# Attention on one Trainium2 core: weighted sums in three passes, output projection summed in PSUM, group loop written out

**Trace summary.** The page is one execution under the profiler, slowest core; times in us unless marked ns, Lnnn a source line. Parts: engine busy times, 40 slices in busy tenths (PEclk is TensorE's granted clock), DMA queues, the critical chain, the costliest instruction groups (busy, mean ns, idle before and its releaser), DMA issues.

```text
span 1841.0 us, 34837 instructions
## 1 busy us (share of the span) xinstructions
PE 1549.8 (84%) x10304; PEld 1425.3 (77%) x10304; DVE 1024.2 (56%) x3416; ACT 778.4 (42%) x2213; POOL 563.5 (31%) x836
## 2 busy tenths in 40 slices
PE   4419993999999999999999999999999995499900
PEld 4419992889888888888888888888888994499900
DVE  4636664455555456555555555655555554766623
ACT  1205553444444444444444444444444443265500
POOL 2764102222323232332333233233232222100076
PEclk9999996999999999999999999999999997699955
DMA  4445443000000000000000000000000002344344
GB/s 160 160 140 176 138 124 137 13 12 2 12 13 10 16 19 6 24 13 12 18 8 24 7 19 15 10 24 13 12 15 10 1 10 96 122 127 127 109 135 142
DMA packets 68865, 102.82 MB, mean 56 GB/s; under 512 B 8912, under 2 KB 56400, under 8 KB 68688
## 3 DMA queue, kind: packets, MB, share of 16 engines
q1 hardware_dynamic: 35664, 43.90, 7.9%
q0 software_dynamic: 13440, 37.77, 6.3%
q10 hardware_dynamic: 19584, 18.88, 3.0%
HBM read 58.57 MB, written 41.94 MB: 55 GB/s over the span
## 4 chain that ended last, share of the span: by engine, by line
PE 47%; issue 18%; POOL 12%; DVE 4%; ACT 1%; DMA 1%; POOLq 0%; DVEq 0%; SPq 0%; ACTq 0%
PE bank L334 10%; PE bank L336 10%; PE bank L335 10%; POOL area L1177 5%; PE bank L470 4%; PE bank L488 3%; PE bank L477 3%; POOL area L1162 3%; POOL stage_plain L1162 3%; PE bank L469 2%; PE bank L489 2%; PE bank L381 1%; DVE bnst L791 1%; PE bank L409 1%; POOL rstd L1145 1%
## 5 line engine op out<-in xcount | busy, mean ns | idle before, releaser
L1177 POOL TENSOR_TENSOR area<-area,rsum 128x128 f32<-128x128 f32 (+1 forms) x512 | 248.5, 506 | 789.5 <-DVE rsum L996 789.3
L596 ACT ACTIVATE area<-bank 128x512 f32<-128x512 f32 (+1 forms) x528 | 282.9, 538 | 436.6 <-PE bank L336 222.9
L334 PE MATMUL bank<-stage_w,xhi 128*128 128x256 f32 (+2 forms) x1088 | 354.5, 326 | 0.1
L686 ACT ACTIVATE area<-area,nmax 128x128 f32<-128x128 f32 (+1 forms) x512 | 228.8, 448 | 276.2 <-DVE nmax L990 276.0
L1002 DVE COPY area<-bank 128x384 f32<-128x384 f32 x256 | 142.5, 557 | 320.6 <-PE bank L477 320.4
L336 PE MATMUL bank<-stage_w,xlo 128*128 128x256 f32 (+2 forms) x1088 | 320.4, 294 | 0.0
L335 PE MATMUL bank<-stage_w,xhi 128*128 128x256 f32 (+2 forms) x1088 | 319.8, 294 | 0.0
L990 DVE CUSTOM_DVE_ANT_0 area<-bank,mask 128x128 f32<-128x128 f32 (+1 forms) x512 | 162.8, 355 | 157.5 <-PE bank L470 154.1
L334 PE MATMUL bank<-xhi,qk 128*128 128x512 f32 x512 | 214.0, 418 | 21.0 <-issue 14.7
L334 PEld LDWEIGHTS bank<-stage_w,xhi 128*128 128x128 f32 (+1 forms) x1088 | 207.9, 191 | 1.9 <-issue 1.6
L335 PEld LDWEIGHTS bank<-stage_w,xhi 128*128 128x128 f32 (+1 forms) x1088 | 208.8, 192 | 0.0
(11 more groups left out here) (112 smaller groups left out, 2813.2 us busy)
## 6 DMA issues: line engine op xcount, KB each, us to landing
area<-x_slots SPq DMA_DIRECT2D x144, 128.0 KB, 2.2
y_rows<-area ACTq DMA_DIRECT2D x72, 256.0 KB, 2.9
area<-ffn_w_dram SPq DMA_DIRECT2D x16, 608.0 KB, 5.6
resid<-x_dram SPq DMA_DIRECT2D x8, 512.0 KB, 7.1
area<-qk_w_dram POOLq DMA_DIRECT2D x8, 512.0 KB, 4.1
area<-vo_w_dram SPq DMA_DIRECT2D x8, 512.0 KB, 4.9
out_dram<-resid SPq DMA_DIRECT2D x8, 512.0 KB, 3.2
x_slots<-mask SPq DMA_DIRECT2D x16, 128.0 KB, 1.8
```

Source lines behind the costliest of these rows:

```text
L334: mm(out_, a_hi, b_hi, start=start, stop=False, **kw)
L596: copy = lambda o, i: nc.scalar.activation(o, i, ACT.Copy)
L686: nc.scalar.activation(prob[b][:, cs], prob[b][:, cs], ACT.Exp, bias=nmax[:, b, i:i + 1], scale=-1.0, accum_out=psum_e[:, b, i:i + 1]).the ...
L1177: p.tensor_tensor(prob[b][:, cs], prob[b][:, cs], rsum[:, b, i:i + 1].to_broadcast([P, w]), ALU.mult).then_inc(norm_done, 1)
```

**Old kernel.**

| | before |
|---|---|
| median of 3 runs | 1842.51 us (1841.08 to 1845.53) |
| the profiled execution's own time | 1842.73 us |
| its span in the trace | 1841.0 us |
| TensorE matmuls, busy | 1549.8 us (84%) |
| TensorE weight loads, busy | 1425.3 us (77%) |
| VectorE, busy | 1024.2 us (56%) |
| ScalarE, busy | 778.4 us (42%) |
| GpSimd, busy | 563.5 us (31%) |
| TensorE in 350 to 1520 us, idle before L334 until "issue" | 12.0 us, 5 times |
| the same, before L477 until GpSimd | 10.3 us, 20 times |
| the same, before L488 until VectorE | 6.8 us, 12 times |
| granted clock from 520 to 1520 us | 0.98 to 1.00 |

**Computes.**

```python
def _L0_attn_ref(x, W_K, W_Q, W_V, W_O):
    ...
    k = jnp.einsum('ihd,bpd->biph', W_K, x)
    q = jnp.einsum('ihd,bpd->biph', W_Q, x)
    v = jnp.einsum('ihd,bpd->biph', W_V, x)
    scores = jnp.einsum('biph,biqh->biqp', k, q)
    ...
    attn = jax.nn.softmax(masked / jnp.sqrt(jnp.float32(d_head)), axis=-1)
    z = jnp.einsum('biqp,biph->biqh', attn, v)
    z_flat = jnp.transpose(z, (0, 2, 1, 3)).reshape(b, pos, -1)
    out = jnp.einsum('df,bqf->bqd', W_O, z_flat)
    return out
...
x = x + 0.5 * _L0_ffn_ref(_layernorm(x, axis=-1), ...)
x = x + _L0_attn_ref(_layernorm(x, axis=-1), L0_attn_W_K, L0_attn_W_Q, L0_attn_W_V, L0_attn_W_O)
x = x + 0.5 * _L0_ffn_ref(_layernorm(x, axis=-1), ...)
```

**Change tried.**

- The weighted sums become three passes. ScalarE copies the transposed probabilities and v to a high fp32r part, VectorE subtracts to get the remainder; before, VectorE made one fp32 copy of the probabilities and ScalarE one fp32 copy of v. The narrow matmul over the later 128 queries becomes three narrow fp32r matmuls.
- The output projection of the 16 heads is summed in two PSUM banks, one for each batch, and VectorE adds it to the residual once a group instead of once a head.
- That bank comes from the layer norm's transposes, which in attention now use the bank of k; the step that reads such a transpose is waited for before the next k.
- In a head's step, ScalarE does the exponentials of batch 0 last, behind the copy of z's high part.
- The loop over groups 1 to 6 is written out on every engine. The scores stay fp32. The on-chip work area grows from 4224 to 5632 columns, and a scratch region for DMA descriptors is set to 8192.

```diff
@@ -176,10 +178,10 @@
         raw_qk = [area[:, 2752 + i * QK_CHUNK:2752 + (i + 1) * QK_CHUNK] for i in range(1)]
         raw_vo = [area[:, i * VO_CHUNK:(i + 1) * VO_CHUNK] for i in range(VO_SLOTS)]
         got_tail = [[area[:, (8 * s + i) * D:(8 * s + i + 1) * D] for i in range(8)] for s in range(2)]
-        q_sb, k_sb = area[:, 0:GT], area[:, GT:2 * GT]
-        v_sb = [[area[:, 1024 + (2 * i + b) * 512:1024 + (2 * i + b + 1) * 512] for b in range(2)] for i in range(2)]
-        prob = [area[:, 3072 + i * 384:3072 + (i + 1) * 384] for i in range(2)]
-        pt_sb = area[:, 3840:4224]
+        q_sb, k_sb = (area[:, i * GT:(i + 1) * GT] for i in range(2))
+        v_hi, v_lo = ([area_r[:, 2048 + (2 * j + b) * 512:2048 + (2 * j + b + 1) * 512] for b in range(2)] for j in range(2))
+        prob = [area[:, 4096 + i * 384:4096 + (i + 1) * 384] for i in range(2)]
+        pt_hi, pt_lo = (area_r[:, 4864 + j * 384:4864 + (j + 1) * 384] for j in range(2))
 
         zhi, zlo = (stage_w[:, i, VO_COLS:VO_COLS + GT] for i in range(2))
         got_at = [stage_plain[:, 0, VO_COLS + GT + i * D:VO_COLS + GT + (i + 1) * D] for i in range(4)]
...
@@ -193,8 +195,9 @@
 
         banks = [bank(f"bank{i}") for i in range(8)]
         turn_ps, gu_ps, ht_ps, dn_ps = banks[0:2], banks[2:4], banks[4:6], banks[6:8]
-        q_ps, k_ps, v_ps, s_ps, pt_ps, z_ps, wo_ps = banks[0:7]
-        ln_ps = banks[7]
+        q_ps, k_ps, v_ps, s_ps, pt_ps, z_ps = banks[0:6]
+        wo_ps = banks[6:8]
+        ln_ps, ln_first_ps = k_ps, banks[7]
         RANK_AT = 2 * P
 
 
...
@@ -479,28 +483,33 @@
 
             def attend(H, h, b):
 
-                pe.wait_ge(pt_out, 2 * H + b + 1)
+                pe.wait_ge(pthi_done, 2 * H + b + 1)
                 pe.wait_ge(v_out, H + 1 - h % 2 + b)
                 if b == 0:
                     pe.wait_ge(zlo_done, H)
-                v = v_sb[h // 2 % 2][b]
-                cs = (h % 2) * DH
-                mm(z_ps[:, b * S:(b + 1) * S], v[:, cs:cs + DH], pt_sb[:, 0:S], start=True, stop=False)
-                mm(z_ps[:, b * S + P:(b + 1) * S], v[:, 256 + cs:256 + cs + DH], pt_sb[:, S:S + P],
-                   start=False, stop=True).then_inc(av_done, 1)
+                c0, c1 = (h % 2) * DH, 256 + (h % 2) * DH
+                all_q, late_q = z_ps[:, b * S:(b + 1) * S], z_ps[:, b * S + P:(b + 1) * S]
+                mm(all_q, v_hi[b][:, c0:c0 + DH], pt_hi[:, 0:S], start=True, stop=False)
+                mm(late_q, v_hi[b][:, c1:c1 + DH], pt_hi[:, S:S + P], start=False, stop=False)
+                mm(all_q, v_lo[b][:, c0:c0 + DH], pt_hi[:, 0:S], start=False, stop=False)
+                mm(late_q, v_lo[b][:, c1:c1 + DH], pt_hi[:, S:S + P], start=False, stop=False)
+                pe.wait_ge(pt_out, 2 * H + b + 1)
+                mm(all_q, v_hi[b][:, c0:c0 + DH], pt_lo[:, 0:S], start=False, stop=False)
+                mm(late_q, v_hi[b][:, c1:c1 + DH], pt_lo[:, S:S + P], start=False, stop=True).then_inc(av_done, 1)
 
             def project_out(H, h, i):
 
                 pe.wait_ge(zlo_done, H + 1)
-                if i == 1:
-                    pe.wait_ge(wo_added, 2 * H + 1)
+                a = H // NH
+                if h == 0 and a >= 1:
+                    pe.wait_ge(wo_added, 2 * (a - 1) + i + 1)
                 for t in range(2):
                     ts = slice((2 * i + t) * P, (2 * i + t + 1) * P)
-                    last = three(wo_ps[:, t * D:(t + 1) * D], zhi[:, ts], zlo[:, ts], wo_hi[:, h // 2, h % 2, :],
-                                 wo_lo[:, h // 2, h % 2, :], True, True)
+                    last = three(wo_ps[i][:, t * D:(t + 1) * D], zhi[:, ts], zlo[:, ts], wo_hi[:, h // 2, h % 2, :],
+                                 wo_lo[:, h // 2, h % 2, :], h == 0 and t == 0, h == NH - 1, skip_group_check=True)
                 last.then_inc(wo_done, 1)
 
-            def head(H, h, new=True, prev=True, prev2=True):
+            def head(H, h, new=True, prev=True, prev2=True, ln_read=None):
 
                 hp, hpp = (h - 1) % NH, (h - 2) % NH
                 if new:
...
@@ -686,6 +715,12 @@
                     nc.scalar.activation(prob[b][:, cs], prob[b][:, cs], ACT.Exp, bias=nmax[:, b, i:i + 1], scale=-1.0,
                                          accum_out=psum_e[:, b, i:i + 1]).then_inc(exp_done, 1)
 
+            def probs_hi(H, b):
+                u = 2 * H + b
+                act.wait_ge(pt_done, u + 1)
+                act.wait_ge(av_done, u)
+                copy(pt_hi, pt_ps[:, 0:3 * P]).then_inc(pthi_done, 1)
+
             def head(H, h, new=True, prev=True, nxt=None):
                 if new:
                     act.wait_ge(q_done, H + 1)
...
@@ -696,15 +731,22 @@
                 if new:
                     act.wait_ge(k_done, H + 1)
                     copy(k_sb, k_ps[:]).then_inc(k_out, 1)
+                if prev:
+                    probs_hi(H - 1, 0)
+                if new:
                     act.wait_ge(v_done, H + 1)
-                    copy(v_sb[h // 2 % 2][h % 2], v_ps[:]).then_inc(v_out, 1)
+                    if prev:
+                        act.wait_ge(av_done, 2 * H - 1)
+                    copy(v_hi[h % 2], v_ps[:]).then_inc(vhi_done, 1)
                     if nxt is not None:
                         x_split(nxt, (v_done, H + 1))
-                    exps(H, 0)
                 if prev:
+                    probs_hi(H - 1, 1)
                     act.wait_ge(av_done, 2 * H)
                     act.wait_ge(wo_done, 2 * H - 2)
                     copy(zhi, z_ps[:]).then_inc(zhi_done, 1)
+                if new:
+                    exps(H, 0)
 
             def attention_group(a, sums, route):
                 for h in range(2, NH):
...
@@ -747,7 +789,7 @@
             head(0, 0, prev=False)
             head(1, 1)
             attention_group(0, True, False)
-            with act.Fori(1, G - 1) as a:
+            for a in range(1, G - 1):
                 attention_group(a, True, True)
             attention_group(G - 1, False, True)
 
...
@@ -995,42 +1047,48 @@
                 dve.wait_ge(exp_done, 2 * u + 2)
                 v.reciprocal(rsum[:, b, :], psum_e[:, b, :]).then_inc(rsum_done, 1)
 
-            def probs_out(H, b):
+            def rest(ready, ps, hi, lo, signal):
+
+                dve.wait_ge(*ready)
+                v.tensor_tensor(lo, ps, f32(hi), ALU.subtract).then_inc(signal, 1)
+
+            def probs_lo(H, b):
                 u = 2 * H + b
-                dve.wait_ge(pt_done, u + 1)
-                dve.wait_ge(av_done, u)
-                v.tensor_copy(pt_sb, pt_ps[:, 0:3 * P]).then_inc(pt_out, 1)
-
-            def add_out(H, xg, i):
-                dve.wait_ge(wo_done, 2 * H + i + 1)
-                r = rows(xg, i * 512, 512)
-                v.tensor_tensor(r, wo_ps[:], r, ALU.add).then_inc(wo_added, 1)
-
-            def head(H, xg2, new=True, prev=True, prev2=True, nxt=None):
+                rest((pthi_done, u + 1), pt_ps[:, 0:3 * P], pt_hi, pt_lo, pt_out)
+
+            def add_out(a, i):
+                dve.wait_ge(wo_done, 2 * NH * (a + 1) - 1 + i)
+                r = rows(a, i * 512, 512)
+                v.tensor_tensor(r, wo_ps[i][:], r, ALU.add).then_inc(wo_added, 1)
+
+            def head(H, h, new=True, prev=True, add=None, nxt=None):
+
                 if prev:
                     row_max(H - 1, 1)
-                if prev2:
-                    add_out(H - 2, xg2, 0)
                 if prev:
-                    probs_out(H - 1, 0)
                     row_sum(H - 1, 1)
+                if add is not None:
+                    add_out(add, 0)
                 if prev:
-                    probs_out(H - 1, 1)
+                    probs_lo(H - 1, 0)
+                if new:
+                    rest((vhi_done, H + 1), v_ps[:], v_hi[h % 2], v_lo[h % 2], v_out)
+                if nxt is not None:
+                    x_split(nxt)
+                if prev:
+                    probs_lo(H - 1, 1)
                 if new:
                     row_max(H, 0)
-                if nxt is not None:
-                    x_split(nxt)
-                if prev2:
-                    add_out(H - 2, xg2, 1)
+                if add is not None:
+                    add_out(add, 1)
+                if prev:
+                    rest((zhi_done, H), z_ps[:], zhi, zlo, zlo_done)
                 if new:
                     row_sum(H, 0)
-                if prev:
-                    dve.wait_ge(zhi_done, H)
-                    v.tensor_tensor(zlo, z_ps[:], f32(zhi), ALU.subtract).then_inc(zlo_done, 1)
 
             def attention_group(a, sums, route):
                 for h in range(2, NH):
-                    head(a * NH + h, a, nxt=a + 1 if sums and h == NH - 1 else None)
+                    head(a * NH + h, h, nxt=a + 1 if sums and h == NH - 1 else None)
                     if sums:
                         if h == 2:
                             result_rows(a + 1, 0)
```

(79 more changed lines are left out.)

21 lines of the change are left out of this document (10 added, 11 removed).

**Outcome.** The kernel now needs 1.6% more time.

The changed kernel takes 1873.88 us (median of 4 runs, 1872.87 to 1875.76), the kernel before 1844.02 us beside it; the ratio is 1.0165, 95% interval 1.0146 to 1.0183. It is 30 us slower.

A forecast was written before the change was run, and what follows sets the result against it. TensorE was taken to bound the attention stage. From 1842.5 us, +11 (sums) - 15 (loop) + 36 (gathers) gave 1874.5, stated as 1870 us because the gather stalls were an upper estimate; range 1810 to 1920.

The forecast's parts named there:

- The sums on TensorE: Attention's weighted sums: three fp32r passes of both widths take 0.69 us against 0.65 us in fp32, +11 us in all.
- The written-out loop: Loop over groups on TensorE: a turn costs 2.48 us, so six turns written out give back 15 us.
- The gathers: GpSimd's gathers delay batch 1's normalisation, so TensorE waits about 2.6 us in each of 14 heads, +36 us, an upper estimate.
- some 3 us later: Batch 0's exponentials on ScalarE, behind z's high part, and so GpSimd's gathers, which end near 848.3 instead of 844.95.
- the shorter queue of VectorE: VectorE's reduced work pays back the some tenths of a us lost in the heads with scatters.
- is not the bound: Output sums kept in PSUM relieve VectorE, which does not bound the kernel; no term in the sum.

**Why the prediction came out near the time, and where its terms were wrong.**

The forecast was 1870 us (1810 to 1920) and the kernel took 1873.9 us. That the total came this near is luck: of its terms none had the right size, one was missing, and the errors cancelled.

The main cause: the steps that feed the three-pass sums. ScalarE now makes the high parts and VectorE the remainders, one behind the other, in lists where other work stands ahead of them. With the sums and their feeding put back to fp32 and all else of the change kept, the kernel took 1818.6 us, 55 us less. With TensorE's six passes alone on top of that it took 1821.9 us, so the passes cost 3 us and the feeding 52 us. With the feeding but a single fp32 sum, and GpSimd's first gathers of each group moved out of the way, it took 1854.4 us; with feeding and passes and the gathers so moved 1852.2 us, so 21.7 us of the 52 come back by moving the gathers.

**The sums on TensorE: forecast +11 us, measured 3 us.** The step was that a narrow fp32r pass costs 0.11 us because its weight load sets the pace, and a sum of three wide and three narrow passes 0.69 us against 0.65 in fp32. The mechanism was right: with the narrow passes cut from 128 to 64 columns the pair still came every 0.23 us and the time fell by 1.9 us only. The size was off: six passes take 0.64 us by their starts, the first pair 0.18 us and the other two 0.23 us each, where the forecast took 0.23 us for all three. Where 0.04 us is multiplied by 256, the second digit of a row decides the term. The Trainium skill, on the page "TensorE: Matmul & The Clock Gate", section "LDWEIGHTS (loading the stationary operand)", puts the load of 128 columns at 128 / 1.2 ns, about 107 ns; the trace agrees, with 16 loads and 8-column matmuls from 838.40 to 840.11 us in the kernel before, 0.107 us each, and 0.115 us a load in the passes.

**The written-out loop: forecast -15 us, measured -20 us.** The step was that TensorE's 2.48 us of idle time at a turn comes back six times. For a turn that was near, but the trace has the idle time five times, of 2.2 to 2.7 us, 12.0 us in all. With the loop alone written out the kernel took 1823.6 us, because a stretch at half clock after one turn went too (3.4 us) and VectorE's waits ahead of the sums shrank (2.5 us). Writing out the loop was the best part of the change.

**The gathers: forecast +36 us, measured 21.7 us when moved, about 15 us of it new.** In seven of the eight groups GpSimd issues four gathers behind heads 3 and 6, ahead of a normalisation that TensorE needs. This is the term that carried the forecast, and its failed step is that the exponentials, and with them the gathers, come "some 3 us later" in all 14 heads with gathers. The direction was right: batch 0's exponentials now wait for the high part of z, which waits for the head's last sum. But the normalisation of batch 0 moved from 0.76 to 1.95 us after the head's start, 1.2 us. The wait of 2.6 us came about only behind a group's first gathers (2.1 to 2.9 us), where the kernel before had already waited 1.0 us; behind the second it is 0.3 us in six groups of seven. There TensorE does router matmuls ahead of the head, from 853.12 to 854.87 in one group, which gives GpSimd 1.75 us; group 0 has no router matmuls, and there the second wait is 2.1 us too. The forecast read only the second gather's rows. What made the term larger again is the clock: after five of the waits TensorE was granted 1.2 GHz for a while, at 1.7 us each. With the first gathers set between the two normalisations of the next head, the waits went, one stretch was left in place of five, and the kernel took 1852.2 us. Not all of these 21.7 us came with the change: with the passes alone and the gathers in their old place TensorE waited 12.4 us for GpSimd, against 20.2 us in the changed kernel, and the clock fell once inside the attention, not five times. By these rows the change added about 8 + 4 x 1.7 = 15 us there (an estimate).

**The copies and subtractions that feed the sums: forecast nothing, measured +30 to 37 us.** The forecast gave them no price. Of ScalarE's and VectorE's lists it said only that the exponentials come later and that "the shorter queue of VectorE" pays back some tenths. VectorE's list did get shorter, by 51 us in all. But what TensorE waits for now passes through both engines: the transposes, ScalarE's high part, then VectorE's remainder, where one copy on VectorE stood before. In the quietest heads that costs under 0.1 us, in others nearly 0.5 us. Where VectorE has residual or routing work, its late row maxima hold up ScalarE's exponentials, these the copy of k and that copy the high part: up to 1.41 us of wait before the sum, 15.4 us in 20 heads. The Trainium skill, on the page "TensorE: Matmul & The Clock Gate", section "Architectural detail: the array is 16× 32×32, not 1× 128×128", calls ScalarE and VectorE strict first-in first-out; by that rule a ready copy can't pass exponentials that wait, and the trace agrees: the transposes were started at 868.55 and the copy at 871.36, right behind the exponentials and the copy of k.

**The projection summed in PSUM and the bank of k shared: forecast nothing, measured -5 us** between 1823.6 us (loop alone) and 1818.6 us, beside intervals of about 3 us on each side. The step was that relieving VectorE gains nothing because it "is not the bound". On average it isn't, at 56% busy. But the change takes 240 of the 256 additions of 0.69 us off its list, and TensorE waited for its copy ahead of the sums: 5.3 us with the loop alone written out, 0.6 us with the projection summed in PSUM as well.

The sum as measured: 1844 - 20 (loop) - 5 (projection) + 3 (passes) + 52 (feeding) = 1874 us. Of the 52 us, 22 come back with the first gathers moved and 30 are left; counted by what the change added, about 15 are the gathers with their clock and 37 the rest. How that rest splits between the reordered exponentials, the high parts and the remainders was not tried one by one, so the cause is shown for the feeding as a whole and argued for its parts.

**What to carry to other kernels.**

Before a product is split to save passes, price the steps that make its parts: the sums here cost TensorE the same in three passes as in fp32, and the steps that feed them cost some 50 us, though both feeding engines are half idle. What counts is what stands ahead of them in their engine's list, in the head where that list is longest, not in the average one. A long block on a side engine (here four gathers, 5 us) belongs behind the piece that TensorE needs soonest and ahead of one that it needs later: moved so by one place, the first gathers of a group left no wait behind them, and the kernel was 22 us faster. And an engine that is half idle can still be what the bound engine waits for at some places: taking additions off VectorE gained 5 us.

**What the runs showed of the hardware.**

- The passes of 256 and 128 columns in fp32r, each with its own 128x128 weights, come as a pair every 0.23 us, and so do passes of 256 and 64 columns: at 128 columns and below a pass here is paced by its weights' load, about 0.115 us.
- A turn of the loop over a long body costs TensorE 2.2 to 2.7 us of idle time. The Trainium skill, on the page "Advanced Engine Details and Errata", section "Control Flow Timing", has about 51 ns for a branch and 108 ns for compare and branch; for a whole turn of this body the measured 2.2 to 2.7 us decides, and what fills it the profile calls only "issue".
- Waits of TensorE of the same length, 2.09 and 2.08 us, ended once in a stretch at 1.2 GHz (granted clock 0.73 and 0.93 in two windows of 5 us) and once with 1.00 throughout. Five of the eight waits of 2.1 us and more had it; with the narrow passes cut to 64 columns seven of the same eight did. Of two waits of 1.91 and 1.93 us, in the kernel with the passes alone and in the one with fp32 sums, the first had it and the second not. Each such stretch cost about 1.7 us.
